# Router logits computed with the router weights stationary and turned back, a ring of three pairs, folding on GpSimd and ScalarE, and a first load in more pieces

## The edit

- Logits: four matmuls for each two pairs with the router weights (128x32) stationary and 512 columns of zT moving, instead of sixteen with 128 rows of zT stationary and 32 columns moving. The result lies turned (32x512) in a bank of its own; ScalarE copies it (save_lt), and TensorE turns it back with four transposes one pair later (turn_logits). The routing reads one bank, and each prefix sum shares the bank of the turned logits.
- The ring of z holds three pairs instead of four.
- The products of the fold of qkv_w go from VectorE to GpSimd (fold_products), their sums to ScalarE (fold_sums), spread over the first sequence; the shift of the weights is cut in two, and fold_A, fold_B, chain_t(0) and chain_m(0) come earlier in TensorE's list.
- The first sequence is loaded in four pieces instead of three, and the loads behind it are ordered anew; its factors come in four groups.
- The transposes of the first expert's rows come before the last two pairs of the output, their rest (low_xnT) before the last two sums, and the second expert's rows are cleared by GpSimd after the third sequence is stored, not by VectorE.

```diff
-GROUPS = ((0, 0, 2), (0, 2, 8), (0, 8, J), (1, 0, JH), ...)
+GROUPS = ((0, 0, 2), (0, 2, 4), (0, 4, 8), (0, 8, J), (1, 0, JH), ...)
-RING = 4
+RING = 3
-    LOADS = [[slice(0, 2), slice(2, 8), slice(8, 16)]] + ...
+    LOADS = [[slice(0, 2), slice(2, 4), slice(4, 8), slice(8, 16)]] + ...
+            def fold_products(o):
+                if o >= len(fold_tmp):
+                    pool.wait_ge(fold_summed, o - len(fold_tmp) + 1)
+                nc.gpsimd.tensor_tensor(fold_tmp[o % len(fold_tmp)][:], wqkv[:, o, :], nb_[:], ALU.mult).then_inc(fold_step, 1)
+                pool.wait_ge(fold_step, 2 * o + 1)
+                nc.gpsimd.tensor_tensor(wqkv[:, o, :], wqkv[:, o, :], nw[:], ALU.mult).then_inc(fold_step, 1)
-                for j in (2 * k, 2 * k + 1):
-                    to = logit_bank(u)[:, (j - j0) * 2 * E:(j - j0 + 1) * 2 * E]
-                    rows = slice(j * P, (j + 1) * P)
-                    for c in range(KC):
-                        mm(to, zT_hi[ZT_OF[b]][:, c, rows], wg2[:, c, :], start=(c == 0), stop=False)
-                        last = mm(to, zT_lo[ZT_OF[b]][:, c, rows], wg2[:, c, :], start=False, stop=(c == KC - 1))
+                pe.wait_ge(zT_lo_ready, pairs_before(b, 2 * n + 2))
+                columns = slice(4 * n * P, (4 * n + 4) * P)
+                for c in range(KC):
+                    mm(lt_ps[0:2 * E, :], wg2[:, c, :], zT_hi[ZT_OF[b]][:, c, columns], start=(c == 0), stop=False)
+                    last = mm(lt_ps[0:2 * E, :], wg2[:, c, :], zT_lo[ZT_OF[b]][:, c, columns], start=False, stop=(c == KC - 1))
+                last.then_inc(lt_done, 1)
+            def turn_logits(b, n):
+                u = unit_of(b, n)
+                pe.wait_ge(lt_saved, PAIRS // 2 * b + n + 1)
+                if 4 * n == UNITS[u][1] and u > 0:
+                    pe.wait_ge(logits_read, u)
+                for j in range(4 * n, 4 * n + 4):
+                    last = nc.tensor.transpose(lg_ps[:, j * 2 * E:(j + 1) * 2 * E],
+                                               lgT[:, (j - 4 * n) * P:(j - 4 * n + 1) * P], ident[0:2 * E, 0:2 * E])
+            def save_lt(b, n):
+                act.wait_ge(lt_done, PAIRS // 2 * b + n + 1)
+                nc.scalar.activation(lgT[:], lt_ps[0:2 * E, :], ACT.Copy).then_inc(lt_saved, 1)
+            def fold_sums(o):
+                act.wait_ge(fold_step, 2 * o + 2)
+                tmp = fold_tmp[o % len(fold_tmp)]
+                nc.scalar.activation(tmp[:], tmp[:], ACT.Copy, accum_out=dots[:, o:o + 1])
+                nc.scalar.activation(wqkv[:, o, :], wqkv[:, o, :], ACT.Copy, accum_out=sums[:, o:o + 1]).then_inc(fold_summed, 1)
 # TensorE's list
             for k in range(PAIRS):
                 transposes(1, k)
-                if k < 2:
-                    logits(0, PAIRS - 2 + k)
+                if k % 2 == 0:
+                    turn_logits(*((1, k // 2 - 2) if k > 2 else (0, k // 2 + 2)))
+                if k == 6:
+                    prefix(0, 6)
+                if k % 2 == 1:
+                    logits(*((1, k // 2 - 1) if k > 1 else (0, 3)))
                 gram(1, k)
-                if k >= 2:
-                    logits(1, k - 2)
-                if k == 3:
+                if k == 2:
                     chain_mirror(0)
                 if k == 4:
-                    prefix(0)
+                    fold_A()
+                if k == 6:
+                    fold_B()
...
             transposes(3, 0)
-            logits(2, PAIRS - 2)
-            logits(2, PAIRS - 1)
+            turn_logits(2, 2)
+            logits(2, 3)
             transposes(3, 1)
             gram(3, 0)
+            turn_logits(2, 3)
+            chain_mirror(1)
...
             for k in range(PAIRS):
                 out_pair(3, k)
-            xn_transposes(0, 0)
-
-            pe.wait_ge(o_summed, NB * PAIRS)
+                if k == PAIRS - 3:
+                    xn_transposes(0, 0)
+            pe.wait_ge(o_summed, NB * PAIRS - 2)
 # ScalarE's list
             normalise(0, 5)
+            save_lt(0, 0)
+            fold_sums(0)
             save_hi(0, 4)
             normalise(0, 6)
+            fold_sums(1)
...
             normalise(2, 1)
-            shift_weights()
+            save_B()
             save_hi(1, 7)
             save_gram(1)
 # VectorE's list
-            fold_dots(range(0, 4))
...
-            fold_scale(range(2, 6))
-            fold_shift()
```

More of the change, by code:

```diff
@@ L204, in program @@
         w2 = sb("w2", [P, HC, C])
-        xg = two("xg", [P, S, C])
+        xg = [sb("xg0", [P, S, C])]
+        relu = [sb("relu0", [P, CAP])]
         split_weights(0)
@@ L215, in program @@
         hT_lo = sb("hT_lo", [P, HC, CAP], F32R)
-        relu = two("relu", [P, CAP])
+        relu.append(sb("relu1", [P, CAP]))
         res = two("res", [P, S, C])
-        sb("unused", [P, S, C])
+        xg.append(sb("xg1", [P, S, C]))
+        sb("unused", [P, 2, C])
         split_weights(1)
-        sb("unused_too", [P, J, C])
         consts_made = sem("consts_made")
@@ L262, in program @@
         M_lo_ready = sem("M_lo_ready")
+        lt_done = sem("lt_done")
+        lt_saved = sem("lt_saved")
         logits_done = sem("logits_done")
+        logits_read = sem("logits_read")
         shifted_ready = sem("shifted_ready")
@@ L360, in _ @@
             load_x(0, 0)
+            load_x(0, 1)
             sp.dma_start(wg[:], Wg.rearrange("(k p) e -> p k e", p=P)).then_inc(router_w_loaded, 16)
-            sp.dma_start(bgb[:], bg.rearrange("(a e) -> a e", a=1).to_broadcast([P, E])).then_inc(router_w_loaded, 16)
-            for n in range(1, 3):
+            for n in range(2, 4):
                 load_x(0, n)
-            load_x(1, 0)
+            sp.dma_start(bgb[:], bg.rearrange("(a e) -> a e", a=1).to_broadcast([P, E])).then_inc(router_b_loaded, 16)
             sp.dma_start(wqkv[:], qkv_w.rearrange("(k p) c -> p k c", p=P)).then_inc(fold_w_loaded, 16)
@@ L479, in _ @@
             factors(2)
+            pool.wait_ge(fold_w_loaded, 64)
+            for o in range(4):
+                fold_products(o)
+            factors(3)
             add_xn(0, 2)
             add_xn(0, 3)
-            factors(3)
-            for k in range(PAIRS // 2, PAIRS):
+            for o in range(4, 6):
+                fold_products(o)
+            add_xn(0, 4)
+            factors(4)
+            for k in range(5, PAIRS):
                 add_xn(0, k)
+            factors(5)
             add_xn(1, 0)
-            factors(4)
             add_xn(1, 1)
@@ L544, in scatter @@
                     scatter_tile(q, s)
+            pool.wait_ge(xg_cleared, 1)
+            gather_x(0, 0)
+            pool.wait_ge(o_stored[2], 32)
+            nc.gpsimd.memset(xg[1][:], 0.0).then_inc(xg_cleared, 1)
             pool.wait_ge(xg_cleared, 2)
-            gather_x(0, 0)
             gather_x(1, 1)
@@ L581, in _, with shift_router @@
                 mm(bank[7][:, 0:P], tri[:], ones[:], start=True, stop=True)
-            pe.wait_ge(router_w_loaded, 32)
-            mm(ch_ps[:, 0:E], share0[:], wg[:, 0, :], start=True, stop=False)
-            mm(ch_ps[:, 0:E], share1[:], wg[:, 1, :], start=False, stop=True).then_inc(wg_shift_done, 1)
             pe.wait_ge(consts_made, CONSTS)
+            def shift_router():
+                pe.wait_ge(router_w_loaded, 16)
+                mm(ch_ps[:, 0:E], share0[:], wg[:, 0, :], start=True, stop=False)
+                mm(ch_ps[:, 0:E], share1[:], wg[:, 1, :], start=False, stop=True).then_inc(wg_shift_done, 1)
             def transposes(b, k):
@@ L609, in gram, with logits @@
                 last.then_inc(z_read, 1)
[L611 to L615, removed]
+            def logits(b, n):
+                if (b, n) == (0, 0):
                     pe.wait_ge(wg_ready, 1)
[L617 to L621, removed]
-                for j in (2 * k, 2 * k + 1):
-                    to = logit_bank(u)[:, (j - j0) * 2 * E:(j - j0 + 1) * 2 * E]
-                    rows = slice(j * P, (j + 1) * P)
-                    for c in range(KC):
-                        mm(to, zT_hi[ZT_OF[b]][:, c, rows], wg2[:, c, :], start=(c == 0), stop=False)
-                        last = mm(to, zT_lo[ZT_OF[b]][:, c, rows], wg2[:, c, :], start=False, stop=(c == KC - 1))
-                if 2 * k + 2 == UNITS[u][2]:
+                else:
+                    pe.wait_ge(lt_saved, PAIRS // 2 * b + n)
+                if PREFIX_BEFORE.get((b, n), 0) > 0:
+                    pe.wait_ge(prefix_read, PREFIX_BEFORE[b, n])
+                pe.wait_ge(zT_lo_ready, pairs_before(b, 2 * n + 2))
[4 more added lines that the diff above has]
+                last.then_inc(lt_done, 1)
@@ L644, in turn_rows @@
                     for c in range(KC):
-                        nc.tensor.transpose(ch_ps[:, (oc * KC + c) * P:(oc * KC + c + 1) * P],
-                                            wp[:, c, oc * P:(oc + 1) * P], ident[:])
```

(198 more changed lines are left out.)

106 lines of the change are left out of this document (59 added, 47 removed).

## The program it belongs to

```python
xn = layernorm(x)                      # no weights
# attention without softmax, on h = layernorm(xn) * norm_w + norm_b
qkv = h @ qkv_w.T + qkv_b
q, k, v = split(qkv)
o = ((q @ k.T) / sqrt(256)) @ v
attn = xn + (o @ proj_w.T + proj_b)
# mixture of experts on the same xn
score = softmax(xn @ Wg + bg); gate = max(score); idx = argmax(score)
pos = position of the token in its expert; keep = pos < 512
hdn = relu(xf_of_expert @ W1 + b1)
y = hdn @ W2 + b2
out = x + attn + (y[idx, pos] * gate where keep)
```

## Baseline

| what | value |
|---|---|
| time, median of 3 runs | 560.38 us (560.2 to 563.33) |
| the profiled execution's own time | 562.9 us |
| its span in the trace | 561.1 us |
| mean granted TensorE clock | 0.983 |
| TensorE busy | 537.3 us (96%) |
| VectorE, ScalarE, GpSimd busy | 374.8, 334.2, 361.2 us |
| chain that ended last | TensorE 91%, VectorE 3%, ScalarE 2%, DMA 1%, issue 1% |

### Profiler output for the unedited kernel

The page is one execution under the profiler, slowest core; times in us unless marked ns, Lnnn a source line. Parts: engine busy times, 40 slices in busy tenths (PEclk is TensorE's granted clock), DMA queues, the critical chain, the costliest instruction groups (busy, mean ns, idle before and its releaser), DMA issues.

```text
span 561.1 us, 10919 instructions
## 1 busy us (share of the span) xinstructions
PE 537.3 (96%) x3609; PEld 498.2 (89%) x3609; DVE 374.8 (67%) x776; ACT 334.2 (60%) x552; POOL 361.2 (64%) x459
## 2 busy tenths in 40 slices
PE   6899799999998999999999999999999999999992
PEld 5899799899998989899898998989989899898992
DVE  4789777657666758567575675756757667576640
ACT  3575855554563945749457484584855848558440
POOL 3361746875653777687786776867768677686212
PEclk9899699999999999999999999999999999999998
DMA  8900020022758562644626536155361653626001
GB/s 291 341 5 1 2 77 3 1 79 93 261 155 304 187 238 45 232 165 138 235 53 227 169 105 234 59 193 170 109 213 57 215 184 103 227 67 216 28 24 37
DMA packets 41931, 77.76 MB, mean 139 GB/s; under 512 B 9965, under 2 KB 29949, under 8 KB 39986
## 3 DMA queue, kind: packets, MB, share of 16 engines
q1 hardware_dynamic: 30642, 54.10, 28.2%
q0 software_dynamic: 11264, 23.34, 13.1%
HBM read 62.35 MB, written 17.04 MB: 141 GB/s over the span
## 4 chain that ended last, share of the span: by engine, by line
PE 91%; DVE 3%; ACT 2%; DMA 1%; issue 1%; SPq 0%; POOLq 0%; DVEq 0%; ACTq 0%
PE bank L841 11%; PE bank L840 11%; PE bank L842 11%; PE bank L822 10%; PE bank L823 10%; PE bank L824 10%; PE bank L607 5%; PE bank L716 3%; PE bank L717 3%; PE bank L718 3%; PE bank L596 2%; PE bank L807 2%; PE bank L627 2%; PE bank L608 2%; PE bank L626 2%; PE bank L695 1%
## 5 line engine op out<-in xcount | busy, mean ns | idle before, releaser
L963 ACT ACTIVATE relu<-bank,b1T 128x512 f32<-128x512 f32 x128 | 88.2, 689 | 129.6 <-PE bank L824 118.6
L840 PE MATMUL bank<-w_hi,hT_hi 128*128 128x256 f32 x512 | 146.1, 285 | 0.0
L1289 DVE TENSOR_TENSOR hT_lo<-relu,hT_hi 128x512 fp32r<-128x512 f32 x128 | 88.4, 692 | 86.0 <-ACT hT_hi L964 84.3
L842 PE MATMUL bank<-w_hi,hT_lo 128*128 128x256 f32 x512 | 144.9, 283 | 0.0
L841 PE MATMUL bank<-w_lo,hT_hi 128*128 128x256 f32 x512 | 144.9, 283 | 0.0
L822 PE MATMUL bank<-xnT_hi,w_hi 128*128 128x512 f32 x256 | 99.9, 390 | 1.6 <-DVE xnT_lo L1289 1.6
L823 PE MATMUL bank<-xnT_lo,w_hi 128*128 128x512 f32 x256 | 99.8, 390 | 0.0
L824 PE MATMUL bank<-xnT_hi,w_lo 128*128 128x512 f32 x256 | 99.7, 390 | 0.0
L841 PEld LDWEIGHTS bank<-w_lo,hT_hi 128*128 128x128 f32 x512 | 98.3, 192 | 0.0
L840 PEld LDWEIGHTS bank<-w_hi,hT_hi 128*128 128x128 f32 x512 | 98.2, 192 | 0.0
L842 PEld LDWEIGHTS bank<-w_hi,hT_lo 128*128 128x128 f32 x512 | 98.2, 192 | 0.0
(11 more groups left out here) (148 smaller groups left out, 922.8 us busy)
## 6 DMA issues: line engine op xcount, KB each, us to landing
w<-in_L_ffn_W SPq DMA_DIRECT2D x32, 1024.0 KB, 7.8
out<-xs SPq DMA_DIRECT2D x8, 1024.0 KB, 4.3
xs<-in_L_attn_x SPq DMA_DIRECT2D x7, 1024.0 KB, 8.9
slot_records<-meta,dst POOLq DMA_INDIRECT x64
L<-in_L_ffn_b SPq DMA_DIRECT2D x8, 128.0 KB, 5.7
key<-in_L_ffn_b SPq DMA_DIRECT2D x8, 128.0 KB
xg<-in_L_attn_x,idx_x POOLq DMA_INDIRECT x64, 6.2
res<-out,idx_o POOLq DMA_INDIRECT x64
```

The lines of the kernel that those rows point to most:

```text
L840: mm(y, hT_hi[:, n, rows], w2_hi[q][:, n, :], start=(n == 0), stop=False)
L842: last = mm(y, hT_lo[:, n, rows], w2_hi[q][:, n, :], start=False, stop=(n == HC - 1))
L963: nc.scalar.activation(relu[n % 2][:], h_ps[n % 4][:], ACT.Relu, bias=bias)
L1289: return v.tensor_tensor(lo, value, hi.bitcast(F32), ALU.subtract)
```

## On the chip

The kernel now needs 1.6% more time.

The changed kernel took 571.38 us (median of 4 runs, 570.11 to 571.83) beside 561.86 us for the kernel of before (560.2 to 563.65): a ratio of 1.0165, 95% interval 1.0121 to 1.021. It is slower by 9.5 us, where 551 us was forecast.

The account below looks back on a forecast made before the run. TensorE was taken to bound the stretch the change acts in. Savings of 4.5 + 5 + 2 + 1 us less 4.5 us were put at 8 to 10 us, so 551 us from 560.4, range 544 to 558.

Parts of the forecast that it names:

- The logits' matmul time: Router logits: eight narrow matmuls a pair, 1.6 us for two pairs, become 1.36 us; about 4.5 us saved over sixteen times.
- The wait at the shift of the weights: TensorE runs dry during ScalarE's 2.48 us weight shift; cutting it in two, away from the hand-over, gives 5 us back.
- The wait ahead of the experts: TensorE's wait from 176.52 us to the first expert matmuls near 178.5 goes behind two output pairs: 2 us saved.
- The smaller first loads: At the kernel's start, smaller first loads may bring 1 to 2 us; 1 us entered in the sum.
- What comes: Added cost: ScalarE's sixteen copies and twelve sums make TensorE wait 3 to 4 us in the first sequence; later last logits about 1.
- The term of 1 us for the last logits: Ahead of the output, the last logits come a turn later, costing about 1 us.
- The strongest way to the other side: ScalarE lags through two sequences, TensorE's gaps bring clock 0.54 for 10 us or more: 564 us; slower by over 1%: 0.09.

## Review

### Why the prediction was wrong

Forecast were 551 us from 560.4, faster by 8 to 10 us; measured were 571.4 beside 561.9, slower by 9.5.

**The main cause.** The router's logits in their new form pass from TensorE to ScalarE (a copy) and back to TensorE (four transposes), and these hand-overs stand in the fixed lists of both engines where each makes TensorE wait. Taking the new form away and leaving all the rest of the change took the time from 571.4 to 562.2 us (the kernel of before beside it: 561.8), and TensorE's waits between 10 and 190 us from 21.2 to 9.8 us. The old form's matmuls cost some 3.5 us more (11.5 us less idling, and the experts 8.0 us sooner, at the same time on the lower clock), and the waits that go are worth three times that. Keeping the new form, and moving three things in the lists instead (the turning back behind the pair's Gram part, the folding matmul one pair later, the last prefix sum a pair earlier), gave 562.4 us. That doesn't show the new form to be cheap if well placed: two of the three moves go for waits that stand with the old form too (3.3 us at the folding matmul, 2.5 us for the first expert's rows), TensorE still idled 16.2 us where the old form has 9.7, and about half of the gain came by the clock (6.8 us at 1.2 GHz before the experts instead of 17.1). The old form with those two moves was not run. With neither did the kernel get faster than before.

- **The logits' matmul time: right, with a slip in the sum.** Forecast: four matmuls at 0.23 and four transposes at 0.11, 1.36 us for two pairs instead of 1.6. That is 0.24 us, and sixteen times it 3.8 us, not the 4.5 that was entered. The trace has the matmuls at 80.12 to 81.04 and the transposes at 84.06 to 84.50: 1.36 us. The saving shows in the account: the experts start 8.5 us later, with 11.0 us more of TensorE's idling from 10 us up to there and 3.4 us more at 1.2 GHz (by estimate 1.7 us lost), which leaves some 4 us less work; the run with the old form gives 3.5. The Trainium skill's page "TensorE: Matmul & The Clock Gate", section "LDWEIGHTS (loading the stationary operand)", has the load of weights go by their columns; for 128 of them its formula gives an estimate of about 107 ns. The spacing in this trace agrees, with the old narrow matmuls starting 0.11 us apart.
- **The wait at the shift of the weights (5 us back): wrong.** The shift of the attention weights was cut in two and TensorE's use of it was moved ahead by a sequence, so the wait moved too: 2.9 us idle, and then eight matmuls in 3.75 us at half the clock where 1.97 is usual. The prediction looked at the cut and not at where TensorE would stand when the second half was done. Moving the folding matmul one pair later took the wait from 2.9 to 0.3 us, but alone it gave just 1.5 us.
- **The wait ahead of the experts (2 us back): wrong.** The transposes of the first expert's rows were moved ahead of two pairs of output, but the rows weren't there: the last routing's records went out from 157.5 us instead of 146.7, and TensorE waited 2.4 us. Putting the last prefix sum and its placing back to their former places took that wait away; the kernel took 2.1 us less, near the scatter of the runs.
- **The smaller first loads (1 us in the sum): in part.** TensorE transposed the second pair's z at 12.2 us instead of 14.4, but then waited 3.0 us for z, and the fifth pair came at 22.2 us instead of 23.0. No run isolates the loads.
- **What comes (3 to 4 us of waits in the first sequence, 1 us for the later last logits): this is the step that failed most, in size, in place and in its reason.** TensorE's idle time grew by 1.1 us from 10 to 40 us and by 6.2 us from 40 to 100 us; at the turned logits alone it waited 7.0 us in seven waits up to 100 us. The term of 1 us for the last logits was 3.1 us: the transposes of the output stage waited 4.6 us for VectorE instead of 1.5. The reason given was that ScalarE would have more work than time, and that a ring of three pairs would keep it from running ahead. The first half found no support: with twelve sums taken off ScalarE and put on VectorE the kernel took 575.5 us, 4 us more. Of the second half, a ring of three costs nothing in the kernel of before (561.09 us beside 561.08), but in the changed one the normalisation ahead of the logits' copy waits for the Gram part by way of that ring; how much of the waits a ring of four would take away is open. What was missed is the order: the copy of the logits behind that normalisation, and the turning back ahead of the next Gram part, so that 1.6 us of ScalarE's work has only 0.4 us of TensorE's to hide behind. The places are in the diff's two lists. The Trainium skill's page "PSUM — Partial Sum Buffer", section "Engine vs sequencer instructions", says that ScalarE's queue is strictly first in, first out and that matmuls start and complete in program order; the trace agrees: TensorE stood 1.28 us in front of the turning back with a Gram part ready behind it.
- **The strongest way to the other side (564 us, by ScalarE's lag and the lower clock)** named the right direction and the right engine, but not the reason, and was too near. The lower clock was a small part of the loss: 17.1 us at 1.2 GHz (of the two levels, 1.2 and 2.4) between 10 us and the experts, against 13.7 before.

What stays open: the three moves gave 1.5, 3.0 and 2.1 us alone, none of them clear of the scatter of the runs, and 8.9 together. In the single moves TensorE idled as long as before them (21.9, 21.4 and 20.6 us up to the experts, against 21.2), as a wait taken away came back further on: the folding matmul waited 4.1 us instead of 2.9 once the turns were moved. With all three it idled 16.2 us. How much of the 2.3 us beyond the sum is scatter, and why the lower clock came for 6.8 us only, isn't settled.

### What to carry to other kernels

A cheaper form of an operation that needs one more trip to another engine and back is paid in waits, and these are read off the lists: for each hand-over, write down what stands ahead of it in the giving engine's list and what the taking engine has left to do until it gets there. A 1.6 us stretch of ScalarE (a normalisation and the copy) behind 0.4 us of TensorE's work cost 1.28 us at the place shown; with the Gram part's 1.3 us put between, TensorE waited 1.5 us at the turns instead of 7.0, but as much more at other places. So count all the waits of the bounding engine, and its time at the lower clock, before a move is called a gain: single moves left TensorE's 21 us of idling as they were, and only the three at once, with 16.2 us idle and 6.8 us at the lower clock instead of 17.1, gave 8.9 us.

### What the runs showed of the hardware

- An engine with less to do didn't deliver sooner here: with ScalarE's busy time from 30 to 40 us down from 9.36 to 7.33 us, TensorE's waits for its copies rose from 7.0 to 9.1 us, and ScalarE itself stood 1.66 us for the routing of VectorE, which had been given that work, ahead of one of them.
- Granted clock: after 2.9 us of idling TensorE ran fold_A at half the clock, and the row from 50 to 60 us has 0.66; where the idling at that place was 0.3 us or less (fold_A one pair later) the clock there stayed whole. In the run with only the prefix sum moved, the same 2.94 us of idling came without a fall of the clock from 50 to 60 us (1.00), so one and the same gap doesn't always bring it.
- A ring of three pairs instead of four changed nothing in the kernel of before: 561.09 beside 561.08 us.
